# Biases of gates, queries, keys and values folded into centred projection weights; output bias added to the residual rows on GpSimd

## The diff under test

Every projection weight W becomes `gamma * W - mean over D of (gamma * W) + bias / D`, once, in place. The normalised rows are stored as `xn + 1`. Since a normalised row sums to 0 over D and a column of the centred weights without bias does too, `(xn + 1) @ W'` is `(gamma * xn) @ W + bias`. The mean and the bias row come from two matmuls into one bank, at chunks 13 to 16 on TensorE; VectorE applies them ahead of the masks of chunks 14 to 17. The four weight blocks are loaded before chunk 9. GpSimd adds the output bias to the residual rows when these have arrived.

```diff
+WEIGHTS_AT = 8
+FOLD_AT = 13
 (sync)
-                if n == NCH - 1:
-                    sp.dma_start(wa_sb[:], w_a).then_inc(wa_in, 16)
-                    sp.dma_start(wqkv_sb[:, 2 * INNER:3 * INNER], w_qkv[:, 2 * INNER:3 * INNER]).then_inc(wv_in, 16)
                 if n == NCH:
-                    sp.dma_start(wqkv_sb[:, 0:2 * INNER], w_qkv[:, 0:2 * INNER]).then_inc(wqk_in, 16)
                     sp.dma_start(wout_sb[:], w_out.rearrange("(c p) d -> p c d", p=P)).then_inc(wout_in, 16)
+                if n == WEIGHTS_AT:
+                    sp.dma_start(wa_sb[:], w_a).then_inc(weights_in, 16)
+                    sp.dma_start(wqkv_sb[:], w_qkv).then_inc(weights_in, 16)
 (GpSimd: the selector `part` is gone)
+                pool.wait_ge(small_in, 16 * 4)
+                pool.wait_ge(res_in, 16 * (half + 1))
+                nc.gpsimd.tensor_tensor(rows[:, half * NU:(half + 1) * NU, 0:D], rows[:, half * NU:(half + 1) * NU, 0:D],
+                                        bo_bc[:].rearrange("p (a d) -> p a d", a=1).broadcast_to([P, NU, D]), ALU.add)\
+                    .then_inc(res_biased, 1)
 (ScalarE)
-                nc.scalar.activation(xnT[:], norm_bank(half), ACT.Copy, scale=gamma_sb[:, 0:1]).then_inc(xnT_done, 1)
+                nc.scalar.activation(xnT[:], norm_bank(half), ACT.Identity, bias=1.0).then_inc(xnT_done, 1)
-                    nc.scalar.activation(kraw[:, i % 2, :], bank[2], ACT.Identity, bias=bk_sb[:, hp:hp + 1])\
-                        .then_inc(k_raw, 1)
+                    nc.scalar.activation(kraw[:, i % 2, :], bank[2], ACT.Copy).then_inc(k_raw, 1)
-                    nc.scalar.activation(gl[:, hp, :], bank[4 + hp], ACT.Exp, scale=-1.0,
-                                         bias=nba_sb[:, hp:hp + 1]).then_inc(gate_exp, 1)
+                    nc.scalar.activation(gl[:, hp, :], bank[4 + hp], ACT.Exp, scale=-1.0).then_inc(gate_exp, 1)
 (VectorE; bias_parts, nba_sb and sel0 are gone)
+                nc.vector.tensor_scalar(gamma_mean[:], mean_w[:], gamma_sb, -1.0, ALU.mult, ALU.mult).then_inc(const_dve, 1)
+            def fold(m):
+                w = projection_weights(m)
+                dve.wait_ge(fold_ps, m + 1)
+                nc.vector.scalar_tensor_tensor(w, w, gamma_sb, bank[4 + m], ALU.mult, ALU.add).then_inc(folded, 1)
-                if 6 <= n < 10:
-                    bias_parts(n - 6)
+                if FOLD_AT < n <= FOLD_AT + 4:
+                    fold(n - FOLD_AT - 1)
-                    dve.wait_ge(res_in, 16 * (of + 1))
+                    dve.wait_ge(res_biased, of + 1)
-                    nc.vector.scalar_tensor_tensor(qs[:, i % 2, :], query_bank(half, hp), bq_sb[:, hp:hp + 1], gl[:, hp, :],
-                                                   ALU.add, ALU.mult).then_inc(q_done, 1)
+                    nc.vector.tensor_tensor(qs[:, i % 2, :], query_bank(half, hp), gl[:, hp, :], ALU.mult).then_inc(q_done, 1)
 (TensorE)
+            def fold(m):
+                if m == 0:
+                    pe.wait_ge(const_dve, 1)
+                    pe.wait_ge(weights_in, 32)
+                w = wa_sb[:] if m == 0 else wqkv_sb[:, (m - 1) * INNER:m * INNER]
+                nc.tensor.matmul(bank[4 + m], gamma_mean[:], w, start=True, stop=False)
+                nc.tensor.matmul(bank[4 + m], mean_w[0:1, :], b_all_sb[0:1, m * INNER:(m + 1) * INNER], start=False, stop=True)\
+                    .then_inc(fold_ps, 1)
+                if FOLD_AT <= n < FOLD_AT + 4:
+                    fold(n - FOLD_AT)
                 multiply_chunk(n)
-                    nc.tensor.matmul(bank[2][:].rearrange("p (u d) -> p u d", u=NU), sel0[:],
-                                     bias_b[:, BO].rearrange("p (a d) -> p a d", a=1).broadcast_to([3 * NX, NU, D]),
-                                     start=True, stop=False)
-                        mm = nc.tensor.matmul(o[:], sel0[:], bias_b[:, BV], start=False, stop=True)
-                            mm = nc.tensor.matmul(o[c:c + GQ, :], sel0[:, 0:GQ], bias_b[:, BV], start=False, stop=True,
-                                                  tile_position=(0, c))
```

More of the change, by code:

```diff
@@ L65 @@
 ZERO_AT = (NCH + 3, NCH + 6, NCH + 9, NCH + 12)
-NCONST = 15
+NCONST = 14
 NO_TOKEN = 4096
@@ L82, with build @@
 NBIAS = INNER + D
-def build(nc, x_t, w_main, w_rest, m_main, m_rest, gamma, w_qkv, bq, bk, b_v, w_a, ba, w_out, b_out,
-          w_s, b_s, w1b1, w2, b2, out):
+def build(nc, x_t, w_main, w_rest, m_main, m_rest, per_dim, w_qkv, b_all, w_a, w_out, b_out,
+          b_s, w1b1, w2, b2, out):
     ctx = ExitStack()
@@ L107, in build @@
         wout_sb = sb("wout_sb", [P, HP, D])
[L108 to L113, removed]
+        per_dim_sb = sb("per_dim_sb", [P, 1 + NX])
+        gamma_sb = per_dim_sb[:, 0:1]
+        ws_sb = per_dim_sb[:, 1:1 + NX]
+        gamma_mean = sb("gamma_mean", [P, P])
+        b_all_sb = sb("b_all_sb", [1, 4 * INNER])
+        bo_bc = sb("bo_bc", [P, D])
         bs_bc = sb("bs_bc", [P, NX])
@@ L117, in build @@
         mean_w = sb("mean_w", [P, P])
-        sel0 = sb("sel0", [3 * NX, P], BF16)
         ones_bf = sb("ones_bf", [P, P], BF16)
@@ L138, in build @@
         pidx8 = sb("pidx8", [P, 1], I32)
-        pmod = sb("pmod", [P, 1], I32)
-        pmod_f = sb("pmod_f", [P, 1])
         tok = sb("tok", [P, 1], I32)
-        part = sb("part", [P, 4])
         zero_rows = sb("zero_rows", [P, ZERO_TILES, ROW])
@@ L188, in build @@
         owner_i = sb("owner_i", [P, TILES], I32)
[L191 to L194, removed]
         b2_bc = sb("b2_bc", [P, NX * D])
@@ L219, in build @@
         small_in = sem("small_in")
[L220 to L224, removed]
+        weights_in = sem("weights_in")
+        fold_ps = sem("fold_ps")
+        folded = sem("folded")
         wout_in = sem("wout_in")
@@ L229, in build @@
         res_in = sem("res_in")
+        res_biased = sem("res_biased")
         zeroed = sem("zeroed")
@@ L492, in _ @@
                                     pattern=[[1, NX], [-1, NX]], channel_multiplier=0).then_inc(const_pool, 1)
[L494 to L498, removed]
             link(nc.gpsimd.memset(zero_rows[:], 0.0))
@@ L534, in _ @@
         def _(act):
-            for dst, src in ((gamma_sb[:], gamma), (bq_sb[:], bq), (bk_sb[:], bk), (ba_sb[:], ba), (ws_sb[:], w_s),
-                             (bs_bc[:], b_s.broadcast_to([P, NX]))):
+            for dst, src in ((per_dim_sb[:], per_dim), (bs_bc[:], b_s.broadcast_to([P, NX])), (b_all_sb[:], b_all),
+                             (bo_bc[:], b_out.broadcast_to([P, D]))):
                 act.dma_start(dst, src).then_inc(small_in, 16)
-            act.dma_start(bias_f[:, BV], b_v.broadcast_to([3 * NX, INNER])).then_inc(bias_in, 16)
-            act.dma_start(bias_f[:, BO], b_out.broadcast_to([3 * NX, D])).then_inc(bias_in, 16)
             act.preload_act_table_set("natural_log_exp_and_others")
-            act.wait_ge(small_in, 16 * 6)
-            act.wait_ge(const_dve, 1)
             count = [0]
@@ L602, in gate_sum @@
                     if half == 0 and hp == 0:
-                        act.wait_ge(bias_done, 1)
                         act.wait_ge(vv_zeroed, 1)
-                    nc.scalar.activation(gl[:, hp, :], bank[4 + hp], ACT.Exp, scale=-1.0,
-                                         bias=nba_sb[:, hp:hp + 1]).then_inc(gate_exp, 1)
+                    nc.scalar.activation(gl[:, hp, :], bank[4 + hp], ACT.Exp, scale=-1.0).then_inc(gate_exp, 1)
                 for hp in range(HP):
@@ L712, in constants @@
                 link(nc.vector.tensor_single_scalar(pidx8[:], pidx[:], -EH, ALU.bitwise_and))
-                link(nc.vector.tensor_single_scalar(pmod[:], pidx[:], NX - 1, ALU.bitwise_and))
-                link(nc.vector.tensor_copy(pmod_f[:], pmod[:]))
                 link(nc.vector.tensor_tensor(tok[:], pidx[:], pidx8[:], ALU.add))
@@ L719, in constants, with projection_weights @@
                     link(nc.vector.tensor_single_scalar(row_token[:, t, :], tok[:], u * UB * E + half * EH, ALU.add))
[L720 to L741, removed]
+                dve.wait_ge(small_in, 16 * 4)
+                nc.vector.tensor_scalar(gamma_mean[:], mean_w[:], gamma_sb, -1.0, ALU.mult, ALU.mult).then_inc(const_dve, 1)
+            def projection_weights(m):
+                return wa_sb[:] if m == 0 else wqkv_sb[:, (m - 1) * INNER:m * INNER]
+            def fold(m):
+                w = projection_weights(m)
+                dve.wait_ge(fold_ps, m + 1)
+                nc.vector.scalar_tensor_tensor(w, w, gamma_sb, bank[4 + m], ALU.mult, ALU.add).then_inc(folded, 1)
             nc.vector.memset(maskt[0:KREM, GT, :], 1.0).then_inc(ones_in, 1)
@@ L747, in _ @@
                     constants()
-                if 6 <= n < 10:
-                    bias_parts(n - 6)
+                if FOLD_AT < n <= FOLD_AT + 4:
+                    fold(n - FOLD_AT - 1)
                 if n == 11:
                     dve.wait_ge(colmean_ps, 1)
```

(40 more changed lines are left out.)

## The program it belongs to

```python
h = einsum('bg,egp->bep', x, weight * mask) + bias          # 64 x 16 x 128
xn = rms_norm(layernorm(h)) * gamma                          # sum over D of rms_norm(layernorm(h)) is 0
q, k, v = split(xn @ w_qkv + b_qkv)                          # 8 heads of 64
a = sigmoid(xn @ w_a + b_a); a_cum = cumprod(a over tokens)  # gates
attn = causal((q * 64**-0.5 * a_cum) @ (k / max(a_cum, 1e-8)).T)
h = h + (attn @ v) @ w_out + b_out
h = h + prob_max * expert_ffn[argmax](layernorm(h))          # 8 experts, 128 -> 512 -> 128
```

## Baseline

| | |
|---|---|
| time, median of 3 | 227.76 us |
| profiled execution: its time, its span | 229.26 us, 227.2 us |
| mean granted TensorE clock | 0.977 |
| PE, DVE, ACT, POOL busy | 185.8, 173.3, 61.2, 42.3 us |
| 28 to 40 us: PE, DVE busy; GB/s | 7.24, 9.95 us; 425 |
| 50 to 60 us: PE, DVE busy; GB/s | 8.61, 10.00 us; 418 |
| 60 to 70 us: PE, DVE busy; GB/s | 8.48, 8.93 us; 397 |
| 78 to 100 us: PE, DVE busy; GB/s | 22.00, 19.80 us; 415 |
| 100 to 133 us: PE, DVE busy; GB/s | 30.60, 32.00 us; 324 |

### One profiled run, no edit

The page is one execution under the profiler, slowest core; times in us unless marked ns, Lnnn a source line. Parts: engine busy times, 40 slices in busy tenths (PEclk is TensorE's granted clock), DMA queues, the critical chain, the costliest instruction groups (busy, mean ns, idle before and its releaser), DMA issues.

```text
span 227.2 us, 3927 instructions
## 1 busy us (share of the span) xinstructions
PE 185.8 (82%) x1465; PEld 92.2 (41%) x1465; DVE 173.3 (76%) x281; ACT 61.2 (27%) x141; POOL 42.3 (19%) x69
## 2 busy tenths in 40 slices
PE   0079674679889999999989899999998696999980
PEld 0012111121212432345533136325787344999970
DVE  0447879999997999788999975697774774788730
ACT  1000000000001429721110002669521402766640
POOL 7970000000000110000000001010005250366651
PEclk9999799999999999999999999999999799999996
DMA  7899999999999999999989705960000012320000
GB/s 176 315 404 420 423 427 417 423 423 418 418 385 418 417 414 409 422 418 295 421 304 388 303 0 169 420 247 3 3 4 27 24 48 63 78 76 26 15 25 0
DMA packets 13006, 57.28 MB, mean 252 GB/s; under 512 B 2656, under 2 KB 5378, under 8 KB 7740
## 3 DMA queue, kind: packets, MB, share of 16 engines
q1 hardware_dynamic: 10964, 54.85, 61.6%
q0 software_dynamic: 1088, 2.12, 2.7%
q10 hardware_dynamic: 936, 0.08, 0.3%
HBM read 52.47 MB, written 5.02 MB: 253 GB/s over the span
## 4 chain that ended last, share of the span: by engine, by line
PE 43%; DVE 25%; DMA 16%; issue 6%; SPq 3%; ACT 2%; POOL 2%; DVEq 0%; POOLq 0%
DVE ring L689 18%; DMA ring<-in_w_main 9%; PE bank L1033 7%; PE bank L1277 6%; PE bank L1287 6%; DMA ring<-in_w_rest 5%; PE bank L1163 4%; PE bank L1084 3%; PE bank L1130 3%; PE bank L1170 2%; PE bank L1192 2%; PE bank L1210 2%; PE bank L1147 2%; PE bank L1140 2%; SPq L391 1%
## 5 line engine op out<-in xcount | busy, mean ns | idle before, releaser
L1033 PE MATMUL bank<-ring,xT 128*64 128x512 f32 (+1 forms) x320 | 82.4, 643 | 26.8 <-DVE ring L689 15.5
L689 DVE TENSOR_TENSOR ring<-ring,maskt 128x2048 f32<-128x2048 f32 (+1 forms) x39 | 85.3, 2230 | 9.7 <-DMA ring<-in_w_main 9.5
L1033 PEld LDWEIGHTS bank<-ring,xT 128*64 128x64 f32 (+1 forms) x320 | 21.3, 143 | 80.2 <-DVE ring L689 40.5
L560 ACT ACTIVATE hraw<-bank 128x512 f32<-128x512 f32 x2 | 1.2, 597 | 86.2 <-DVE stats L693 86.2
L516 POOL DMA_DIRECT2D h_rows<-hraw x4 | 2.4, 606 | 115.8 <-ACT hraw L560 115.8
L526 POOL DMA_INDIRECT out_tower<-kraw,ks x15 | 16.8, 1123 | 20.3 <-DVE kraw L1001 12.0
L652 ACT ACTIVATE cum<-bank,att 128x128 f32<-128x128 f32 x60 | 17.1, 368 | 8.4 <-PE bank L1277 8.3
L1277 PE MATMUL bank<-gl,att 128*128 128x128 f32 x120 | 16.2, 278 | 0.8 <-ACT gl L642 0.6
L1277 PEld LDWEIGHTS bank<-gl,att 128*128 128x128 f32 x120 | 14.6, 192 | 1.6 <-ACT gl L642 1.1
L509 POOL DMA_INDIRECT sorted_rows<-rows,slot_i x8 | 7.8, 970 | 28.9 <-DVE slot_i L775 27.1
L1041 PE MATMUL bank<-restart,ones_bf 128*128 128x512 bf16 x42 | 11.2, 417 | 0.0
(11 more groups left out here) (158 smaller groups left out, 220.7 us busy)
## 6 DMA issues: line engine op xcount, KB each, us to landing
ring<-in_w_main SPq DMA_DIRECT2D x38, 1024.0 KB, 13.0
sorted_rows<-zero_rows SPq DMA_DIRECT2D x4, 726.0 KB, 16.2
ring<-in_w1b SPq DMA_DIRECT2D x1, 2064.0 KB, 8.4
ring<-in_w SPq DMA_DIRECT2D x1, 2048.0 KB, 13.0
maskt<-in_m_main SPq DMA_DIRECT2D x3, 512.0 KB, 14.1
xT<-in_x_t SPq DMA_DIRECT2D x1, 1248.0 KB
ring<-in_w_main SPq DMA_DIRECT2D x2, 512.0 KB
ks<-sorted_rows SPq DMA_DIRECT2D x15, 66.0 KB, 1.8
```

Source lines behind the costliest of these rows:

```text
L689: nc.vector.tensor_tensor(v[:, r:r + step], v[:, r:r + step], m, ALU.mult).then_inc(masked, 1)
L1033: mm = nc.tensor.matmul(sums(half)[s * B:(s + 1) * B, :], xT[0:k, t, :], v[0:k, i, s * NU:(s + 1) * NU, :], start=(t == GT - 1), stop=(t = ...
```

## A guess before measuring

The prediction took the kernel to be bound there first by the weight stream, then by VectorE. It summed 227.8 + 5.9 (later statistics) - 3.5 (bias matmuls and a few tenths) to about 230.2 us, range 227.4 to 232.2 us.

## Timing with the edit

Slower: a run takes 3.4% more time than it did.

The changed kernel takes 235.91 us (median of 4 runs, 235.09 to 236.49), beside 227.85 us for the kernel before on the same chip: a ratio of 1.0342, 95% interval 1.0313 to 1.0371. It is 8.1 us slower.

What follows compares the result with a forecast made beforehand.

Steps and rivals of the forecast that it cites:

- GpSimd's two additions: Output bias added to the residual rows on GpSimd: claimed early enough to cost nothing.
- Ten dropped bias matmuls: On the chain: ten bias matmuls of 0.32 to 0.33 us each no longer run, 3.2 us given back.
- the fold term: Chunks 12 to 16: four fold steps on TensorE start the first half's statistics 5 to 6.4 us later; 5.9 in the sum.
- The base of the fold term: Kernel before: VectorE never waits from 29.88 us until chunk 20's late piece; first half's statistics start at about 71.7 us.
- The weights' load: Projection weights before chunk 9 delay the chunks behind by about 2.4 us; chunk 20 arrives only about 1.2 us later.
- The rival: Folds hide, chunk 20's arrival still starts the statistics: 225.5 us; faster by over 0.3% was given 0.15.

## Looking back

### Why the direction was right and the size a third of the measured one

The prediction was slower, 230.2 us with a range up to 232.2 us; the kernel takes 235.9 us. The main cause is the one forecast: eight fp32 matmuls of 512 columns were put on TensorE between chunks 12 and 16, 8.4 us in a stretch in which TensorE had 0.3 to 0.55 us of idle time a chunk. Without the fold steps the changed kernel took 230.0 instead of 235.9 us, and with one of the two matmuls in each, 231.4 us: the folds are 5.9 of the 8.1 us.

What failed were the terms around it, in size and in one case in kind. GpSimd's two additions were put at nothing and cost 2.0 us. Ten dropped bias matmuls were put at 3.2 us given back and gave 1.8 us. Together that is 3.4 of the 5.7 us by which the forecast missed. Another 1.4 us is a base read from one late trace, and 0.5 us the fold term at its upper bound. The rest, about 0.4 us, is not assigned.

- **GpSimd, the largest miss.** "GpSimd's addition is early enough to cost nothing" looked only at when the result is wanted, which for the second half is 20 us after the addition's end. It cost 2.0 us (235.9 to 233.9 us without the additions), and 2.7 us where the folds were gone too. Each addition lengthens one instruction of VectorE, the first a scan from 2.29 to 3.24 us, the second a cap from 0.69 to 1.58 us, both on the path to the scores: 1.8 us. The Trainium skill, page "SBUF — State Buffer", section "Who interferes with whom", says that VectorE and GpSimd share a port pair as an exclusive lock: when a VectorE instruction in a two-port mode, or with two inputs in SBUF, meets a GpSimd instruction that reads SBUF, the one issued first holds the pair for its whole length and the other is blocked. By that rule the trace agrees: the cap begins at 159.17 us, GpSimd ends at 160.20 us, and the cap ends 0.55 us after that; the scan of the first half ends 2.14 us after the addition beside it. A scan already running was left alone.
- **What is given back.** The prediction's sum had "Given back on the chain: ten bias matmuls", 3.2 us. Taken out of the kernel before alone, they gave 1.8 us. Each stands on the chain of waits, but a second chain ends nearly as late: in the second half VectorE's gates, scans and caps and the first scaled query end at 155.1 us, TensorE's values with their biases at 155.3 us. With the matmuls gone, TensorE stands waiting for 0.8 us in that place, and 0.3 of 1.3 us arrives. The share on the chain overstated what the removal saves, 3.2 against 1.8 us. (There are ten steps of 0.32 to 0.33 us; in the second half's values each is a pair of instructions.)
- **The base of the fold term.** The trace of the kernel before was taken as typical. It was not at this place: the stream's chunk 20 came late, and the same code in another execution (the kernel before without its bias matmuls) started the statistics at 70.25 us, 1.3 us sooner. Nor did VectorE wait for nothing before it: it waited 0.15 us for chunk 19. Measured from there the change delays them by 7.8 us. The profiled execution's own time, 229.26 us beside a median of 227.8, had said so; the sum set marks of a 229.3 us execution against a time of 227.8 us.
- **The fold term.** Forecast: the first half's statistics 5 to 6.4 us later, at 77 to 78 us. Traced: 6.4 us later (71.6 to 78.0 us). The mechanism held, and the size is the upper bound, where the sum had 5.9 us. Each matmul took 1.05 us, the dear end of the estimate of 0.86 to 1.05 us. With VectorE's updates moved two chunks back the kernel still took 233.6 us: VectorE's waits, 4.7 us, were in part only the sign of TensorE's backlog, and 2.3 us of the loss hung on them.
- **The weights' load.** Forecast at 1.2 us later for chunk 20's arrival. In the kernel without folds the statistics started at 72.45 us, 2.2 us after the 70.25 us. This is from one trace each, and the load was not moved by itself. In the end less of it is left: the changed kernel without folds and additions takes 227.3 us, the kernel before without its bias matmuls 226.3 us, so that the early load, less the dropped bias splitting and the shorter instructions (a key copy 0.60 instead of 0.69 us, a scaled query 0.68 instead of 0.75 us), costs 1.0 us.
- **The rival.** That the folds hide behind chunk 20's arrival (225.5 us) was excluded by VectorE's idle time: before chunk 20 it waits for no data, as the fold steps have made it late, and these late masks set the statistics.

The account by the medians: without folds and additions the changed kernel takes 227.3 us beside 228.0 us, so the reshaping of the biases itself gains 0.7 us, and the two ways in which it was paid for cost 8.6 us. That gives 7.9 us; 8.1 us were measured. The account by the traces comes to the same, with less certainty, as each mark is from one execution: 7.8 us at the statistics (from 70.25 us), less 0.6 us from there to the end of the span (155.6 us before, 155.0 after, with the 1.8 us of lengthened instructions in it), plus 0.8 us by which the traced execution of the changed kernel was faster than its median, gives 8.0 us.

### What to carry to other kernels

Before work goes to an engine "with idle time", take that idle time per step of the pipeline, not over the span: TensorE's share of 82% hid that it had 0.3 to 0.55 us a step for 2.1 us of new work, and a delay made in a full stretch is carried to the end. Price the removal of work from one engine by the second chain that ends there, and check what an off-path engine runs beside: a bias addition put on GpSimd was paid for by VectorE. Check the traced execution's time against the median before a mark in it is used as the base of a sum.

### What the runs showed of the hardware that had not been expected

A matmul with a single row as its contraction costs as much as a full one: 1.05 us for 1 x 512 fp32 (L1022) and 1.06 us for 128 x 512 (L1021). The bias row is thus half of a fold's price, and leaving it out gave 4.5 us.

GpSimd and VectorE took turns, both ways. The addition of 128 x 512 fp32 has eight records in four traces: the changed kernel, and the same kernel without folds, with one matmul in each fold, and with the updates two chunks later. They are 1.27 to 3.08 us long, yet each ends 1.06 to 1.20 us after the VectorE instruction that was running when it began. The longest is that of the kernel with one matmul in each fold:

```profile
91.18 2.29 DVE L834 TENSOR_TENSOR_SCAN cum<-restart,gl 128x1024 f32<-128x1024 bf16 x1
91.45 3.08 POOL L510 TENSOR_TENSOR rows<-rows,bo_bc 128x512 f32<-128x512 f32 x1 [7.62 <-DMA rows<-h_rows]
93.51 1.58 DVE L839 TENSOR_SCALAR gl<-cum 128x1024 f32<-128x1024 f32 x1
```

The addition itself thus takes about 1.1 us (an estimate from these eight ends; GpSimd's records are rough), and the rest of its record is waiting for VectorE. VectorE's addition of the same shape, with one operand from the banks, took 0.68 us. VectorE's next instruction, a scan with two operands in SBUF or an fp32 cap with one, is in turn not slowed in proportion but held: in all eight cases it ends 2.14 to 2.15 us (a scan, else 2.29 us long) or 0.54 to 0.56 us (a cap, else 0.69 us) after the addition's end, 0.9 to 1.0 us late. What happens to a mask at that time was not seen, as no addition fell beside one.
